# Loading the residual rows during the last state-space row, and the padding of the long taps inside the first stage

## The diff under test

The padding stage is dissolved. The zeros ahead of the long taps come from the lower triangle of a mask, the taps go from DRAM to DRAM, and the first tap plus D is added by GpSimd; all of it is issued by SyncE at the start of the state-space block. The input, the nega constant and the first weight piece are loaded first. The tile of ones is now the part of the causal mask that is all ones. The output weights get buffers of their own, are scaled by ScalarE as it takes their high part, and five of their eight pieces are split in row 0. In the last row VectorE takes the low part of y in place of GpSimd, the output projection runs one step later, and the previous row is finished ahead of the first skip. x2, ke and toep are allocated outside both stages, over the input weights. Once the last input projection is done, x2 is loaded by four DMAs over all 128 partitions; the rows of the last batch are filled with x, and then replaced by two small DMAs, each of half of the positions.

```diff
@@ start of the state-space block, SyncE
+            sp.dma_start(xt[:], io["x"][0].rearrange("(t p) d -> p t d", p=P)).then_inc(x_loaded, 16)
+            sp.dma_start(nega[:], over(io["a_log"], 0, [[0, P], [0, TT], [1, NH]])).then_inc(const_loaded, 16)
+            a, b = pieces[0]
+            sp.dma_start(raw_in[0], io["w_in"][:, :, a:b]).then_inc(in_loaded[0], 16)
...
                 if isinstance(n, int) and n < 0:
-                    sp.wait_ge(out_low, KI)
                     sp.wait_ge(in_low, len(pieces))
...
+            for k in range(KI):
+                sp.dma_start(raw_out[k], io["w_out"][:, k, :]).then_inc(wout_loaded[k], 16)
+            sp.dma_start(first_long[:, 0:1], io["long_taps"][:, 0:1], allow_slow_non_contiguous=True).then_inc(pad_in, 16)
+            sp.dma_start(first_long[:, 1:2], over(io["long_skip"], 0, [[1, NG], [1, 1]])).then_inc(pad_in, 16)
+            sp.dma_start(io["padded"][:, P + 1:], io["long_taps"][:, 1:]).then_inc(keep["padded"], 16)
+            sp.dma_start(io["x1"][:, BATCH - 1, :], io["x"][BATCH - 1]).then_inc(filled, 16)
...
             each_row(sp, row)
-            store(BATCH - 1)
-            hold(sp, stored, 16 * BATCH, sp_held)
+            sp.wait_ge(proj, ROUNDS * BATCH)
+            sp.wait_ge(keep["padded"], 64)
+            rows = io["x1"].rearrange("(h j) b d -> (j b) h d", j=GROUP)
+            sp.wait_ge(filled, 16)
+            for a in range(0, NG, AT_ONCE):
+                sp.dma_start(keep["x2"][:, a:a + AT_ONCE, :], rows[:, a:a + AT_ONCE, :]).then_inc(keep["x1_most"][TT * a // NG], 16)
+            for u in range(2):
+                load_ke(sp, io, keep, u, u)
+                load_toep(sp, io, keep, u, u)
+            for t in range(TT):
+                hold(sp, fin, TT * (BATCH - 1) + t + 1, sp_held)
+                hold(sp, keep["x1_most"][t], 16 * NG // TT // AT_ONCE, sp_held)
+                sp.dma_start(io["x1"][t * P:(t + 1) * P, BATCH - 1, :], xr[:, t, :]).then_inc(keep["last_stored"][t], 16)
+            for t in range(TT):
+                hs = slice(t * NG // TT, (t + 1) * NG // TT)
+                hold(sp, keep["last_stored"][t], 16, sp_held)
+                sp.dma_start(keep["x2"][BATCH - 1::BATCH, hs, :],
+                             io["x1"].rearrange("(h j) b d -> j h b d", j=GROUP)[:, hs, BATCH - 1, :]).then_inc(keep["x1_last"][t], 16)
@@ the output weights' split, ScalarE and VectorE
+                nc.scalar.activation(wt["out_hi"][:, k, :], raw_out[k], ACT.Copy, scale=normw[:, k:k + 1]).then_inc(out_high, 1)
...
+                nc.vector.scalar_tensor_tensor(wt["out_lo"][:, k, :], raw_out[k], normw[:, k:k + 1],
+                                               wt["out_hi"][:, k, :].bitcast(F32), ALU.mult, ALU.subtract).then_inc(out_low, 1)
@@ VectorE's row
+                    if k == 0 and not ahead:
+                        rms_rest(n - 1)
+                        finish(n - 1)
                     if ssm:
                         add_skip(n, u, k)
+                    if not ahead and k > 0:
+                        low(n, k - 1)
...
-                    if not ssm and k == 5:
-                        split_out()
...
+                    if isinstance(n, int) and n == 0 and k + OUT_EARLY < KI:
+                        split_out(k + OUT_EARLY)
@@ TensorE's row
-                    if ssm and k > 0:
+                    if ssm and ahead and k > 0:
                         out_proj(n, k - 1)
+                    if not ahead and k > 1:
+                        out_proj(n, k - 2)
@@ the long convolution, ScalarE and TensorE
-            for g, (a, b) in enumerate(NORMS):
-                act.dma_start(x2[:, a:b, :], io["x1"].rearrange("(h j) b d -> (j b) h d", j=GROUP)[:, a:b, :]).then_inc(x1_loaded[g], 16)
+            squares(0, 0, 0)
             for t in range(*NORMS[0]):
                 stats(t)
...
+                    if lb == 1 and h == 0:
+                        turn_q(0, 0)
...
             pe.wait_ge(masks_set, 2)
-            turn_q(0, 0)
```

More of the change, by code:

```diff
@@ L207, in mamba @@
         raw_in += [piece(xdt[:].rearrange("p t d -> p (t d)"))]
-        raw_out = flat_mix[:, 0:2 * PIECE].rearrange("p (k d) -> p k d", k=KI)
+        upper_ones = causal[:, P:SEQ]
+        later = xc[1][:].rearrange("p c t -> p (c t)")
+        toep_flat = keep["toep"][:].rearrange("p u d -> p (u d)")
+        raw_out = [a[:].rearrange("p u t -> p (u t)") for a in (ysum, yz, sq)]
+        raw_out += [later[:, i * DM:(i + 1) * DM] for i in range(3)] + [toep_flat[:, i * DM:(i + 1) * DM] for i in range(2)]
+        OUT_EARLY = 3
         in_loaded = [sem(f"win_loaded{i}") for i in range(len(pieces))]
         in_high, in_low = sem("win_high"), sem("win_low")
-        wout_loaded = [sem(f"wout_loaded{half}") for half in range(2)]
-        norm_loaded, wout_scaled = sem("norm_loaded"), sem("wout_scaled")
+        wout_loaded = [sem(f"wout_loaded{k}") for k in range(KI)]
+        norm_loaded = sem("norm_loaded")
+        filled = sem("filled")
+        AT_ONCE = 8
+        pad_in, pad_summed = sem("pad_in"), sem("pad_summed")
         out_high, out_low = sem("wout_high"), sem("wout_low")
@@ L260, in mamba @@
         NCONST = 6
-        MASKS = 7
+        MASKS = 6
         XR, ZR = KI // 2, KI // 2
@@ new lines, in _ @@
+            sp.dma_start(io["x1"][:, BATCH - 1, :], io["x"][BATCH - 1]).then_inc(filled, 16)
+            sp.wait_ge(masks_set, MASKS)
+            for a in (0, P // 2):
+                sp.dma_start(io["padded"][:, a:a + P // 2], causal[P - NG:P, 0:P // 2]).then_inc(keep["padded"], 16)
+            sp.wait_ge(pad_summed, 1)
+            sp.dma_start(io["padded"][:, P:P + 1], first_long[:, 0:1], allow_slow_non_contiguous=True).then_inc(keep["padded"], 16)
+            each_row(sp, row)
+            sp.wait_ge(proj, ROUNDS * BATCH)
@@ L404, in row @@
                         gate(n, k)
-                        low(n, k)
+                        if ahead:
+                            low(n, k)
+                            add_squares(n, k)
+                        elif k > 0:
+                            add_squares(n, k - 1)
                         if k == 0:
@@ L409, in row @@
                         cut(n + 1, k - 5)
+                if not ahead:
+                    add_squares(n, KI - 1)
             each_row(nc.gpsimd, row)
@@ L508, in split_in, with split_out @@
                 nc.scalar.copy(wt["in_hi"][:, :, a:b], raw_in[i]).then_inc(in_high, 1)
[L510 to L515, removed]
+            def split_out(k):
+                act.wait_ge(norm_loaded, 16)
+                act.wait_ge(wout_loaded[k], 16)
+                nc.scalar.activation(wt["out_hi"][:, k, :], raw_out[k], ACT.Copy, scale=normw[:, k:k + 1]).then_inc(out_high, 1)
             def row(n, u, ssm, ahead, load):
@@ L521, in row @@
                         split_in(SPLIT_Z[k])
-                    if not ssm and k == 5:
-                        split_out()
+                    if isinstance(n, int) and n == 0:
+                        if k <= OUT_EARLY:
+                            act.wait_ge(out_low, OUT_EARLY + k)
+                        if k + OUT_EARLY < KI:
+                            split_out(k + OUT_EARLY)
+                    if not ssm and k >= KI - OUT_EARLY:
+                        split_out(k - (KI - OUT_EARLY))
                     if ssm:
@@ L740, in row @@
                 for k in range(KI):
+                    if isinstance(n, int) and n == 0 and k == 0:
+                        dve.wait_ge(out_low, OUT_EARLY)
+                    if k == 0 and not ahead:
+                        rms_rest(n - 1)
+                        finish(n - 1)
                     if ssm:
                         add_skip(n, u, k)
-                    if k == 0 and late:
+                    if not ahead and k > 0:
+                        low(n, k - 1)
+                    if k == 0 and late and ahead:
                         rms_rest(n - 1)
@@ L747, in row @@
                         split_in(SPLIT_Z[k])
-                    if not ssm and k == 5:
-                        split_out()
+                    if not ssm and k == 6:
+                        dve.wait_ge(in_low, len(pieces))
+                    if isinstance(n, int) and n == 0 and k + OUT_EARLY < KI:
+                        split_out(k + OUT_EARLY)
                     if ahead:
@@ L785, in row @@
                         scale_x(m, 3)
+                if not ahead:
+                    low(n, KI - 1)
                 if ssm:
@@ L789, in row @@
                     turn_low(m + 1)
+                if not ssm:
+                    for k in range(OUT_EARLY):
+                        split_out(k)
                 if ahead:
@@ L862, in out_proj @@
                 pe.wait_ge(ylo_ready, KI * n + k + 1)
-                if isinstance(n, int) and n == 0 and k == 0:
-                    pe.wait_ge(out_low, KI)
+                if isinstance(n, int) and n == 0:
```

(35 more changed lines are left out.)

67 lines of the change are left out of this document (26 added, 41 removed).

## The program it belongs to

```python
x = x + mamba(layernorm(x))                                 # state-space block
x = x + long_conv(ctx, ctx, layernorm(x), ssm_kernel, D, 8) # long convolution, gated by ctx
x = x + experts(layernorm(x))                               # 2 of 12 experts, 4 of them zero

# state-space block, one batch at a time
zxbcdt = einsum('btd,pd->btp', x, W_in)                     # 2192 columns
dt     = softplus(zxbcdt[..., -16:] + dt_bias)
xBC    = silu(conv_b + causal convolution of 4 taps)
h_t    = h_(t-1) * exp(dt * A) + dt * B_t * x_t ;  y_t = h_t C_t
y      = (y + D * xh) * silu(z)
y      = y * rsqrt(mean(y * y) + eps) * norm_w
out    = einsum('bti,di->btd', y, W_out)
# long convolution: kv[i,j,h,l] = k[i] v[j], causal convolution over l with ssm_kernel[h]
#   (D[h] added to its first tap), times q[i], summed over i
```

## Baseline

| what | value |
|---|---|
| time, median of 3 runs | 1757.89 us (1757.64 to 1762.48) |
| the profiled execution | 1753.42 us, its span 1751.7 us |
| TensorE busy | 1536.8 us, 88% |
| VectorE busy | 1158.8 us, 66% |
| GpSimd busy | 914.6 us, 52% |
| ScalarE busy | 896.1 us, 51% |
| TensorE busy from 77 to 129 us, one row | 51.08 of 52 us |
| TensorE busy from 870 to 903 us, the last row | 21.57 of 33 us |
| TensorE busy from 903 to 922 us, the edge | 0.00 of 19 us |
| last xr load issued | 876.40 us |

### One profiled run, no edit

How to read it: one execution, slowest core, us unless ns; L and a number is a source line. 1 busy time by engine, 2 the same in 40 slices (tenths; PEclk the granted TensorE clock), 3 DMA queues, 4 the chain that set the end, 5 groups by cost and what they waited for, 6 DMA issues and landing times. The chain is left out here.

```text
span 1751.7 us, 30383 instructions
## 1 busy us (share of the span) xinstructions
PE 1536.8 (88%) x8720; PEld 1118.1 (64%) x8721; DVE 1158.8 (66%) x2321; ACT 896.1 (51%) x2052; POOL 914.6 (52%) x1101
## 2 busy tenths in 40 slices
PE   4799999999999999999946888999998838999984
PEld 4688888888888888888723555666655636444431
DVE  5788877778877789777726889888986673000000
ACT  4766677666777666777715433544334350322221
POOL 0244444444344444444445877787877216566653
PEclk9899999999999999999977999999999855999997
DMA  5222222222212222222234211222233184344442
GB/s 181 85 99 99 93 74 83 108 98 99 92 57 96 99 100 91 86 79 85 99 118 153 61 46 45 69 77 65 88 100 109 55 254 176 72 75 77 77 76 44
DMA packets 104506, 164.01 MB, mean 94 GB/s; under 512 B 30209, under 2 KB 56833, under 8 KB 104129
## 3 DMA queue, kind: packets, MB, share of 16 engines
q1 hardware_dynamic: 86224, 126.39, 22.1%
q0 software_dynamic: 9376, 19.55, 6.2%
q10 hardware_dynamic: 8784, 16.78, 2.6%
HBM read 125.91 MB, written 35.74 MB: 92 GB/s over the span
## 5 line engine op out<-in xcount | busy, mean ns | idle before, releaser
L1414 PE MATMUL conv_whole<-kv,toep 128*128 128x512 f32 x640 | 351.5, 631 | 24.1 <-DVE prods L1300 24.1
L819 PE MATMUL ring<-xn_hi,win_hi 128*128 128x256 f32 x1088 | 322.8, 297 | 14.7 <-ACT zs L454 9.6
L819 PE MATMUL ring<-xn_lo,win_hi 128*128 128x256 f32 x1088 | 308.5, 284 | 0.0
L819 PE MATMUL ring<-xn_hi,win_lo 128*128 128x256 f32 x1088 | 307.9, 283 | 0.0
L377 POOL TENSOR_TENSOR yz<-ysum,zs 128x256 f32<-128x256 f32 x128 | 103.2, 806 | 312.3 <-DVE ysum L712 312.3
L618 DVE SCALAR_TENSOR_TENSOR xc<-xraw,convw,xc 128x256 f32<-128x256 f32 x384 | 232.4, 670 | 0.0
L819 PEld LDWEIGHTS ring<-xn_hi,win_hi 128*128 128x128 f32 x1088 | 207.3, 191 | 37.0 <-issue 16.0
L1416 PEld LDWEIGHTS conv_half<-kv,toep 128*128 128x128 f32 x640 | 124.2, 194 | 158.4 <-issue 158.4
L819 PEld LDWEIGHTS ring<-xn_lo,win_hi 128*128 128x128 f32 x1088 | 208.5, 192 | 0.7
L819 PEld LDWEIGHTS ring<-xn_hi,win_lo 128*128 128x128 f32 x1088 | 207.6, 191 | 0.0
L487 ACT ACTIVATE mix<-mix,cum_neg 128x256 f32<-128x256 f32 (+1 forms) x512 | 183.8, 441 | 3.3 <-POOL mix L398 2.9
(11 more groups left out here) (254 smaller groups left out, 3339.9 us busy)
## 6 DMA issues: line engine op xcount, KB each, us to landing
mix<-sums SPq DMA_DIRECT2D x64, 768.0 KB, 5.8
xt<-in_x SPq DMA_DIRECT2D x16, 512.0 KB, 3.6
xr<-in_x SPq DMA_DIRECT2D x16, 512.0 KB, 3.7
x<-xr SPq DMA_DIRECT2D x16, 512.0 KB, 2.8
ke<-in_ctx SPq DMA_DIRECT2D x32, 256.0 KB, 4.0
toep<-padded SPq DMA_DIRECT2D x32, 256.0 KB, 3.8
xn<-xn_b ACTq DMA_DIRECT2D x32, 256.0 KB, 2.0
out<-x SPq DMA_DIRECT2D x32, 256.0 KB, 3.6
```

Of the source, the lines that this page charges most:

```text
L819: mm = nc.tensor.matmul(out, l[a], r[b], start=i == 0, stop=i == len(pairs) - 1)
L1414: nc.tensor.matmul(yw[lb][:], toep[:, u, (lb - mb) * P:(lb - mb + 1) * P], kv[:, u, mb, 0:WB], start=mb == 0, stop=mb == lb)
```

## On the chip

Change in run time: -0.86%.

| | before | after |
|---|---|---|
| time, median | 1758.74 us (4 runs, 1757.64 to 1762.48) | 1741.80 us (4 runs, 1740.52 to 1746.06) |
| ratio to before, 95% interval | 1 | 0.9914 (0.9893 to 0.9934) |
| span of the profiled execution | 1751.7 us | 1739.4 us |
| its own time | 1753.42 us | 1741.13 us |

The account below looks back on a forecast made before the run. The kernel was taken as a series of stages whose edge losses are not made up later, steady rows unchanged. 5.5 + 8 - 1.5 + 14.4 = 26.4 us off gave 1731.5 us, 8 in 10 between 1721 and 1742.

Parts of the forecast that it names:

- Edge: Last row to long convolution: residual load issued behind the last xr load, block ends near 908, VectorE starts 14.4 us earlier.
- First row without a scan: Spreading of sums into mix no longer waits for the output weights' splits: 8 us off, 1.5 us back in row 0.
- Start: Kernel start: without the padding stage, and with input and nega issued first, nega comes about 5.5 us earlier.
- The rival that was named: Big load holds last stores 23 us, row 0's splits eat the start's gains: 1764 us; slower by over 0.3%: 0.03.

## Review

### Why the prediction was right in its direction and too large

The kernel became faster, 1758.7 to 1741.8 us (ratio 0.9914, interval 0.9893 to 0.9934), mainly because the edge between the state-space block and the long convolution got 11.6 us shorter: from the spreading of the last row's running sums over the partitions to the convolution's first product it took 88.4 us before (845.46 to 933.89) and 76.9 after (843.36 to 920.21), and 76.2 to 77.4 in five further traces of kernels with the new edge. What went there is ScalarE's 14 us of issuing the load of the residual rows: from the block's end to its first statistics it took 14.2 us before and 3.3 after. The block itself ends 2.7 us later, counted from the last row's spreading, and the stretch from the first statistics to the first product is 3.4 us shorter, of which the query's turn, moved behind the first matmuls, makes some 1.6 (read from the two traces, not tested alone). This was the main term of the forecast, and it held in kind. The forecast was 26.4 us; the terms one by one:

- **Edge, 14.4 forecast, 11.6 measured.** Right was that ScalarE's 14.1 us of issuing behind the edge go, that the stores and small loads queue behind the big load, and that the block ends no earlier. It ended later than forecast, by 0.9 us: at 906.85, which is 909.0 on the old kernel's scale (the last row came 2.1 us earlier), where 908 was taken. And the path from the block's end to the first product was taken 1.9 us too short: 11.5 us, and it took 13.4 (906.85 to 920.21). ScalarE waited 2.67 us for the small DMAs, and two small VectorE steps of the norm, 0.16 us each otherwise, took 1.49 and 0.65 us while GpSimd built its products. That the faster last row hides under the load was right: it is 6.1 us shorter, and with the old last row put back alone its result still waited for the queued transfers; the first product came 1.8 us later, since the load itself was issued 1.7 us later. It works the other way too: with the old load put back alone the first product came only 3.2 us later, as the quicker last row then shows.
- **First row without a scan, 8 off and 1.5 back forecast; 7.3 off and about 6.6 back measured. This is the step that failed.** The forecast took 8 us off for the split of the output weights moved out of VectorE's way, and gave 1.5 us back for the part of it that now sits in row 0. The spreading of the sums in the first row did come 13.4 us earlier (60.81 to 47.36) and VectorE's first product of the spread sums with the mask 7.6; with the old split put back alone that product was 7.3 us later. But the 1.5 us had no row behind them, and nothing was put down for the rest of the first row. The five splits in row 0 cost 3.4 us: from VectorE's first skip (its first step of row 0, the input times D added to the sum) to row 1's input load it took 49.2 us, 45.8 with these five left out, and 46.4 with the old split. The other three splits stand ahead of the last masked products of the first row, 2.0 us by their rows (69.77 to 71.75). The rest of the first row's loss, 1.7 us (from the mask to the first skip 13.15 us, 9.40 with the old split, less the 2.0), lies where VectorE waits for the high part of the next input, which ScalarE takes from TensorE's transposes: 4.76 us, 2.99 with the old split. With TensorE kept busy in its waits by matmuls whose result is not read, which raised its granted clock in the stretch from 58 to 68 us from 0.51 to 0.87, the 13.15 us fell to 12.0. With the old split put back alone the kernel took 1741.55 us, the same as with the new one.
- **Start, 5.5 forecast, 3.4 measured.** The padding stage's 5.5 us were taken over whole. But the first DMA of the kernel goes out at 0.82 us with or without that stage, so the DMAs began 4.6 us earlier (5.46 to 0.82). ScalarE waits for all the constants together, and the last of them, dtb, ended its wait at 11.85; VectorE began 3.4 us earlier. With the old start put back alone everything up to row 1 was 3.3 to 3.7 us later. In the traces of the kernels before and after even this doesn't show (0.5 us at VectorE's third split of the input weights), since TensorE came to 2.4 GHz (matmuls of 256 columns 0.12 us apart and not 0.21) 6.7 us behind its first transpose in the one and 14.0 in the other. The Trainium skill says of this in "TensorE: Matmul & The Clock Gate", section "What's actually happening", that the activity window of the clock gate is free-running and isn't reset when a kernel starts. The traces agree in that the start of the kernel doesn't fix the moment: with one and the same start the clock rose at 22.8 us in one trace and between 30.0 and 31.3 in four.

Measured terms: 11.6 + 0.7 + 3.4 = 15.7 us, by the ratio 15.1 (its interval is 11.6 to 18.8 us). That the two are so close is partly luck: the terms come from single traces, and the parts that no step of the forecast touches differ by more than that between traces, the rows between row 1 and the last by 5.6 us and the convolution by 10.9. The rival that was named, the last stores held back by the load's whole 23 us, was there in a small part: the finished result waited 5.2 us for its store (894.9 to 900.13), behind the load and the convolution's inputs. The Trainium skill states in "DMA: Bandwidth & Descriptors", section "Queues, rings and completion order", that each of the DMA engines takes the descriptors of one issuing engine in ring order. The stores, issued at 900.13, let the small DMAs go at 904.60, 4.5 us later, where a store of the last row had taken 2.7 before the change. But the kernel's own wait for the load comes on top: the load's last part landed at 899.95, and SyncE had issued the convolution's inputs by 899.93, so this trace doesn't tell which of the two held the stores.

What stays open: the rows between row 1 and the last row took from 719.3 to 724.9 us in nine traces with nearly the same code, and gains at row 1 of 7.1 and 1.65 us shrank to 2.9 and to nothing there. The granted clock was lower in some of these rows; whether a gain at the start makes it so, or chance, wasn't tested. The convolution, from its first product to routing, took from 472.7 to 483.6 us in the same traces (475.1 before, 477.5 after), with a mean granted clock of 0.96 in the shortest and 0.94 in the longest; this wasn't tested either. The early load and the quick last row were taken away one at a time only, and each of these kernels, like the one with the old split, took the time of the changed kernel within the interval. And the 1733.62 us of the kernel with TensorE kept busy is a single run: of its 8.2 us, 3.7 stand at the convolution's first product, and the rest arose in the convolution.

### What to carry to other kernels

Work that is moved out of a waiting stretch has to be priced where it lands: of the 7.3 us won by taking the splits out of the way in the first row, 2.9 us came back in the next row, 2.0 us ahead of the products and 1.7 us as waiting. Where two changes shorten the same stretch (an early load, a quicker row), each can look nearly worthless when it is taken away alone (3.2 and 1.8 us of 11.6). A stage that is taken away at the start isn't worth its whole length: here it took 5.5 us, the first DMA behind it moved by 4.6, and VectorE's first work by 3.4. Extra work that wakes TensorE up has to reach up to the work that it is meant for: with gaps of 1.8 and 1.6 us behind it the raised clock was lost again. Before two traces are compared at the 3 us level, look at where TensorE's matmuls change their distance: the moment differs by 8 us between executions whose code up to there is the same.

### What the runs showed of the hardware that was not expected

- TensorE's matmuls of 256 columns stood 0.21 us apart from 20.3 to 30.9 us, while the granted clock of the window of 20 to 30 us reads 1.00. In the kernel with 20 matmuls ahead, where the clock had risen and fallen before, the same window with the same distance reads 0.56. Up to the first rise the distance of the matmuls tells the level, and the granted clock doesn't.
- From its first transposes TensorE came to 2.4 GHz after 6.1 us (16.7 to 22.8) in one execution and 15.2 us (20.3 to 35.5) in another. With 20 matmuls ahead, from 4.55 to 15.3 us, it came there at 8.4 us and still ran the transposes at 17.15 fast, but was back at 1.2 GHz for the whole first projection (19.8 to 28.9 us), behind gaps of 1.8 and 1.6 us. With 22 of them, up to 17.3 us, and two more matmuls in the gap behind the transposes, the projection ran at 2.4 GHz from its first matmul.
- VectorE's norm steps of 128x2 elements take 0.16 us. One that began at 925.35, just behind the start of GpSimd's product of 128x1536 (925.24 to 928.66), took 3.32 us, up to that product's end.
- An execution of one kernel can lose within the rows what it won at the start: 7.1 us ahead at 120 us, 2.9 us ahead at 840 us. The convolution, whose code is nearly the same in all nine kernels, took from 472.7 to 483.6 us.
